# A last sum turned ahead in PSUM, two final transfers, and a later wait on GpSimd: a change to a two-layer gated cross-attention kernel

## Chip, cores and metric

The kernel runs on all 8 cores of one Trainium2 chip, as one program on eight slices of the batch; the cores exchange nothing. The metric is the device time of the slowest core in microseconds (us).

## What is computed

x holds 128 sequences of 64 tokens with 128 channels; each core has 16 sequences, that is 1024 tokens. Two layers follow each other, each an attention over a context of 64 tokens a sequence and a mixture of experts, each behind a layer norm and a gate:

```python
x = x + tanh(g_xattn[0]) * xattn_0(layernorm(x), ctx, ctx)   # 16 heads of 8
x = x + tanh(g_ffn[0])   * experts_0(layernorm(x))           # 32 experts of 64, a shared one, top 8 in 4 of 8 groups
x = x + tanh(g_xattn[1]) * xattn_1(layernorm(x), ctx, mask)  # 16 heads of 64
x = x + tanh(g_ffn[1])   * experts_1(layernorm(x))           # 8 experts of 512, top 2, gelu
```

The second experts end in, for each token, the sum over 8 experts of weight x (w2 @ hidden + b2).

## The kernel before

All activations of a core stay in SBUF: `x` is 128 partitions x 8 tiles of 128 tokens x 128 channels. Attention works on 4 pairs of tiles, the experts on 2 groups of 4 tiles (512 tokens). Every stage is a block: inside it each engine has a program of its own, written out by hand, and engines wait for each other on semaphores; all of them meet between blocks. Matmuls of the experts are made of three products of high and low parts (`_hi`, `_lo`); the low parts of weights are subtracted by GpSimd.

- `attention_0`. VectorE shifts and sums the softmax, ScalarE takes exponentials and copies out of PSUM, GpSimd divides the probabilities (`normalize(i, t)`, L461, for pair i and tile t) and makes the low parts of the first experts' weights in five chunks (`weights_low(k)`, L476), TensorE scores, turns (`turn`, L738), weighs (`weigh_values`, L753) and projects (`output`, L763). While the last pair is under way, the front of the first experts begins: VectorE finds the variance of tiles 0 to 3 (L69, semaphore `ln.variance_ready`), refines its inverse root (`refine`, L93, L95, L97) and writes z (`f0.normalize`, L107, semaphore `f0.z_ready`); TensorE turns z (L138); ScalarE, which ahead of it has the high part of the last weight chunk (L637), copies the high part and the whole (L143, L144); VectorE subtracts the low part (L148); TensorE makes the router's logits (L155), and only then the last pair's turning, weighing and output. VectorE's last step in the block is the choice of experts (to L249). For the last pair GpSimd's order is: wait for the third `variance_ready`, `weights_low(3)`, division of tile 0, division of tile 1 (lines 508 to 520).
- `experts_0`. 34 steps g (2 groups x 17). GpSimd makes the hidden values' low part in each of the steps 0 to 31 (L960), and beside it, as listed by hand, four pieces of the last weight chunk (`weights_low(part)`, L945, steps 2 to 5, read by the down products of the steps 7, 9, 12 and 14 onwards) and twelve pieces of attention weights (`attention_parts`, L953 and L955, steps 6 to 8 and 12 to 20). SP loads the last quarter of the attention weights once four pieces are made. In step 3 VectorE writes the second group's z (`f0.normalize`, L107), which TensorE turns in step 5 (L138).
- `attention_1`, which the change leaves alone.
- `experts_1`. For each group n and expert e, TensorE makes the up product, ScalarE gelu, ScalarE and VectorE the two parts, and `down_product` (L1596 to L1598) gathers the expert's output, channels x 512 tokens, in one of two banks of `out_e`. `combine(k)` on VectorE (k = 8n + e) adds the bias b2, multiplies by the token's weight (L1684) and adds that to `total` (L1688); the eighth raises `total_ready`. `turn_y(n)` on TensorE turns `total` back to tokens x channels in four transposes into the bank `turned` (L1586), `update(n)` on VectorE adds it to `x` with the gate (L1665, semaphore `x_new`), and SP sends the group's 256 KB out (L1578). For the last group this runs after all products:

```python
for g in range(N * C - LAG, N * C):       # TensorE
    down_product(g)
turn_y(N - 1)
...
for k in range(2 * E1 - 2, 2 * E1):       # VectorE
    combine(k)
update(N - 1)
```

## Time and profile before

| | |
|---|---|
| median of 3 runs (all) | 348.2 us (346.86, 348.2, 365.96) |
| the profiled execution | 347.77 us |
| its span on the slowest core, core 2 | 346.0 us |
| spans of cores 0 to 7 | 344.0, 342.6, 346.0, 345.4, 345.9, 343.9, 343.9, 344.7 us |
| mean granted TensorE clock of the cores | 0.970 to 0.972 |
| busy on core 2 | TensorE 308.0, VectorE 259.3, ScalarE 215.8, GpSimd 145.1 us |

One execution was profiled, and the span runs from a core's first to its last instruction; 1.8 us of the execution's time lie outside it. Times inside the span count from its start. PE is TensorE, PEld its weight loads, DVE VectorE, ACT ScalarE, POOL GpSimd, SP the engine that issues most transfers; a q behind the name is the engine's queue. A granted clock of 1.00 is 2.4 GHz and 0.50 is 1.2 GHz. An instruction's time includes what it stands still after it has started, and the end of one can lie up to 0.1 us behind the start of the next.

### The profile page before, as it was taken

The numbers are of one execution on the slowest core, as the hardware profiler recorded it, in microseconds if no ns is written. First come the engines' busy times: TensorE is split into PE (matmuls) and PEld (weight loads), VectorE is DVE, ScalarE is ACT, GpSimd is POOL, SyncE is SP. The second block draws the span as 40 slices with busy tenths as digits, with TensorE's granted clock in tenths as the row PEclk, the third lists the DMA queues.
The fourth block names the chain that finished last, engine by engine and source line by source line (L and its number), as shares of the span: only waits on it lengthen the run. The fifth ranks groups of instructions, "written<-read, shape, count | busy, mean of one in ns | idle before, by whom it ended". The sixth has DMA issues, their size and how long they took to land. (4 is left out here: it accounts for less than half of the span.)

```text
span 346.0 us, 7499 instructions; the slowest of 8 cores (342.6 to 346.0 us)
## 1 busy us (share of the span) xinstructions
PE 308.0 (89%) x2874; PEld 250.4 (72%) x2874; DVE 259.3 (75%) x532; ACT 215.8 (62%) x369; POOL 145.1 (42%) x127
## 2 busy tenths in 40 slices
PE   0769884798999999999989999989799999999994
PEld 0557663666886778787877988778577778888882
DVE  2767898758768657854788939889578998778876
ACT  1668875734664645455484774745698687878770
POOL 2279787205876998543445865545000000000000
PEclk9978999599999999999999999999999999999998
DMA  3760422000000200000422122100064000800000
GB/s 94 190 192 3 139 78 76 0 3 0 2 1 0 63 1 0 0 2 0 124 63 64 61 65 63 63 5 0 2 117 129 1 3 23 191 32 30 1 1 32
DMA packets 7572, 16.55 MB, mean 48 GB/s; under 512 B 2016, under 2 KB 2656, under 8 KB 7536
## 3 DMA queue, kind: packets, MB, share of 16 engines
q1 hardware_dynamic: 5952, 11.80, 12.5%
q0 software_dynamic: 1152, 4.19, 3.8%
q8 instruction: 23, 0.38, 0.4%
q10 hardware_dynamic: 432, 0.07, 0.1%
q14 instruction: 13, 0.11, 0.1%
HBM read 15.50 MB, written 0.56 MB: 46 GB/s over the span
## 5 line engine op out<-in xcount | busy, mean ns | idle before, releaser
L960 POOL TENSOR_TENSOR e_hidden_lo<-e_hidden,e_hidden_hi 128x512 fp32r<-128x512 f32 x32 | 41.6, 1303 | 32.4 <-ACT e_hidden_hi L984 32.4
L1678 DVE TENSOR_TENSOR e_hidden_lo<-e_active,e_hidden_hi 128x512 fp32r<-128x512 f32 x64 | 43.7, 690 | 13.4 <-ACT e_hidden_hi L1638 11.7
L1647 ACT ACTIVATE e_active<-work,b_sb 128x512 f32<-128x512 f32 x48 | 32.7, 686 | 13.5 <-PE work L1793 12.7
L1049 DVE TENSOR_TENSOR e_raised<-e_up,e_gated 128x512 f32<-128x512 f32 (+1 forms) x34 | 23.4, 689 | 20.7 <-PE e_up L869 15.0
L994 ACT ACTIVATE e_gated<-e_gate 128x512 f32<-128x512 f32 (+1 forms) x34 | 20.2, 595 | 22.2 <-PE e_gate L869 22.0
L1638 ACT ACTIVATE e_hidden_hi<-e_active 128x512 fp32r<-128x512 f32 x48 | 29.9, 623 | 0.0
L984 ACT ACTIVATE e_hidden_hi<-e_hidden 128x512 fp32r<-128x512 f32 x34 | 21.2, 627 | 13.8 <-DVE e_hidden L1031 13.6
L1337 ACT ACTIVATE a_probs<-a_probs 128x1024 f32<-128x1024 f32 x8 | 8.5, 1061 | 22.0 <-DVE a_probs L1224 22.0
L1031 DVE TENSOR_TENSOR e_hidden<-e_spread,e_raised 128x512 f32<-128x512 f32 x32 | 21.7, 680 | 0.0
L461 POOL TENSOR_TENSOR a_probs<-a_probs,a_rden 128x1024 f32<-128x1024 f32 x8 | 15.2, 1906 | 12.3 <-DVE a_rden L542 12.2
L1791 PE MATMUL work<-zT_hi,w_hi 128*128 128x512 f32 x48 | 19.4, 404 | 0.1
L1793 PE MATMUL work<-zT_hi,w_lo 128*128 128x512 f32 x48 | 18.9, 394 | 0.0
L1792 PE MATMUL work<-zT_lo,w_hi 128*128 128x512 f32 x48 | 18.9, 393 | 0.0
L1191 POOL TENSOR_TENSOR w_lo<-a_staging,w_hi 128x1024 fp32r<-128x1024 f32 x6 | 14.5, 2414 | 8.7 <-issue 8.7
L1172 POOL TENSOR_TENSOR a_probs<-a_probs,a_rden 128x512 f32<-128x512 f32 x14 | 14.2, 1038 | 4.4 <-DVE a_rden L1231 4.4
L726 PEld LDWEIGHTS a_scores<-a_ks,a_qm 32*128 32x128 f32 x256 | 10.0, 230 | 7.8 <-issue 4.4
L726 PE MATMUL a_scores<-a_ks,a_qm 32*128 32x64 f32 x256 | 11.1, 322 | 5.1 <-DVE a_probs L533 3.1
L531 DVE TENSOR_REDUCE a_top<-a_scores 128x16 f32<-128x1024 f32 x8 | 9.7, 1213 | 6.2 <-PE a_scores L726 6.2
L867 PE MATMUL e_gate<-zT_hi,w_hi 128*128 128x512 f32 (+1 forms) x34 | 14.0, 411 | 0.3 <-PEq L371 0.3
L738 PE MATMUL a_turned<-ident_sb,a_probs 128*128 128x128 f32 x64 | 11.3, 334 | 3.0 <-POOL a_probs L461 3.0
L886 PE MATMUL late<-e_hidden_hi,w_hi 128*128 128x512 f32 (+1 forms) x34 | 13.7, 404 | 0.0
L888 PE MATMUL late<-e_hidden_hi,w_lo 128*128 128x512 f32 (+1 forms) x34 | 13.4, 395 | 0.0
(273 smaller groups left out, 984.0 us busy)
## 6 DMA issues: line engine op xcount, KB each, us to landing
a_staging<-in_w_moe POOLq DMA_DIRECT2D x8, 512.0 KB, 3.9
e_spread<-f_rows SPq DMA_DIRECT2D x16, 256.0 KB, 6.2
fa_q<-in_w_attn SPq DMA_DIRECT2D x4, 512.0 KB, 6.3
kept_staging<-in_w_moe SPq DMA_DIRECT2D x3, 640.0 KB, 4.9
a_staging<-in_w_moe SPq DMA_DIRECT2D x2, 640.0 KB, 5.4
out<-x_sb SPq DMA_DIRECT2D x2, 256.0 KB, 2.0
x_sb<-in_x SPq DMA_DIRECT2D x1, 384.0 KB, 6.7
ctxT_sb<-in_ctxT SPq DMA_DIRECT2D x1, 384.0 KB, 7.3
```

Source lines behind the costliest of these rows:

```text
L726: last = pe.matmul(scores[:, g, t, half, b, :], q, ks[rows, i % 2, 2 * t + b, :], start=True, stop=True)
L960: pool.tensor_tensor(hidden_lo[:, g % RING, :], hidden[:, g % RING, :], hidden_hi[:, g % RING, :].bitcast(F32), ALU.subtract).then_inc(hid ...
L984: act.activation(hidden_hi[:, g % RING, :], hidden[:, g % RING, :], ACT.Copy, bias=0.0).then_inc(hidden_hi_ready, 1)
L994: act.activation(gated[0:m, g % 2, :], gate[0:m, g % 2, :], ACT.Silu, bias=0.0).then_inc(gated_ready, 1)
L1031: dve.tensor_tensor(hidden[:, g % RING, :], spread[:, j % 2, :], raised[:, g % 2, :], ALU.mult).then_inc(hidden_ready, 1)
L1049: dve.tensor_tensor(raised[0:m, g % 2, :], up[0:m, g % 2, :], gated[0:m, g % 2, :], ALU.mult).then_inc(raised_ready, 1)
L1638: act.activation(hidden_hi[:, g % RING, :], active[:, g % 4, :], ACT.Copy, bias=0.0).then_inc(hi_ready, 1)
L1647: act.activation(active[:, q % 4, :], up_bank(q), ACT.Gelu, bias=s.b1[:, q:q + 1]).then_inc(active_ready, 1)
L1678: dve.tensor_tensor(lo, active[:, g % 4, :], hi.bitcast(F32), ALU.subtract).then_inc(lo_ready, 1)
L1791: pe.matmul(up_bank(q), w_hi, z_hi, start=True, stop=False)
L1792: pe.matmul(up_bank(q), w_hi, z_lo, start=False, stop=False)
L1793: pe.matmul(up_bank(q), w_lo, z_hi, start=False, stop=True).then_inc(s.up_mm, 1)
```

## The change

Three places are edited.

In `attention_0`, for the last pair, GpSimd waits for `f0.z_ready` instead of the third `variance_ready`, divides tile 0 first, and makes `weights_low(3)` between the two divisions.

In `experts_0` the four pieces of weights go to the steps 3 to 6, the attention pieces to the steps 7, 8 and 12 to 21.

In `experts_1`, for the last group, `total` counts as ready after the seventh expert. TensorE then turns it with plain f32 matmuls against the identity, the first half of the tokens into the bank `turned`, the second into a bank of `work`, and leaves the sums open. VectorE makes the last expert's weighted part in two halves, without adding it to `total`; TensorE turns each half onto the same sums; VectorE updates `x` in two halves. SP sends the first half of the last 256 KB, ScalarE's queue the second.

```diff
@@ attention_0, GpSimd
             for i in range(N):
                 if i == N - 1:
-                    pool.wait_ge(s.ln.variance_ready, 3)
+                    pool.wait_ge(f0.z_ready, 1)
+                normalize(i, 0)
+                if i == N - 1:
                     weights_low(i)
-                normalize(i, 0)
@@ experts_0, GpSimd
-                if 2 <= g < 6:
-                    weights_low(g - 2)
-                if 6 <= g < 9:
-                    attention_parts(*fourths[g - 6])
-                if 12 <= g < 21:
-                    attention_parts(*fourths[g - 9])
+                if 3 <= g < 7:
+                    weights_low(g - 3)
+                if g in (7, 8):
+                    attention_parts(*fourths[g - 7])
+                if 12 <= g < 22:
+                    attention_parts(*fourths[g - 10])
@@ experts_1
+        LAST = N * E1 - 1
+        last_y = [turned[:, 0:2 * P], s.work[:, 2, 0:2 * P]]
+        last_part_ready, last_y_mm = sem("last_part_ready"), sem("last_y_mm")
@@ experts_1, SP
-            for n in range(N):
+            for n in range(N - 1):
                 sp.wait_ge(x_new, n + 1)
                 sp.dma_start(s.out[:, 4 * n:4 * n + 4, :], s.x[:, 4 * n:4 * n + 4, :]).then_inc(stored, 16)
-            sp.wait_ge(stored, 16 * N)
+            sp.wait_ge(x_new, N)
+            sp.dma_start(s.out[:, NT - 4:NT - 2, :], s.x[:, NT - 4:NT - 2, :]).then_inc(stored, 16)
+            sp.wait_ge(stored, 16 * (N + 1))
@@ experts_1, TensorE
+            def turn_total():
+
+                pe.wait_ge(total_ready, N)
+                for half in range(2):
+                    for t in range(2):
+                        at = slice((2 * half + t) * P, (2 * half + t + 1) * P)
+                        pe.matmul(last_y[half][:, t * P:(t + 1) * P], total[:, N - 1, at], s.ident[:, :],
+                                  start=(t == 0), stop=False, skip_group_check=True)
+
+            def turn_last_part():
+                for half in range(2):
+                    pe.wait_ge(last_part_ready, half + 1)
+                    for t in range(2):
+                        at = slice((2 * half + t) * P, (2 * half + t + 1) * P)
+                        last = pe.matmul(last_y[half][:, t * P:(t + 1) * P], part[:, LAST % 2, at], s.ident[:, :],
+                                         start=False, stop=True, skip_group_check=True)
+                    last.then_inc(last_y_mm, 1)
...
             for g in range(N * C - LAG, N * C):
                 down_product(g)
-            turn_y(N - 1)
+            turn_total()
+            turn_last_part()
@@ experts_1, ScalarE
+            act.wait_ge(x_new, N + 1)
+            act.dma_start(s.out[:, NT - 2:NT, :], s.x[:, NT - 2:NT, :]).then_inc(stored, 16)
@@ experts_1, VectorE
-                    if e == E1 - 1:
+                    if e == (E1 - 1 if n < N - 1 else E1 - 2):
                         add.then_inc(total_ready, 1)
+
+            def combine_last(half):
+                at = slice(half * 2 * P, (half + 1) * 2 * P)
+                if half == 0:
+                    dve.wait_ge(landed[E1 - 1], 16 * N)
+                    dve.wait_ge(down_mm, 4 * N * E1)
+                dve.scalar_tensor_tensor(out=part[:, LAST % 2, at], in0=out_e[:, LAST % 2, at], scalar=s.b2[:, E1 - 1:E1],
+                                         in1=spread[:, E1 - 1, at], op0=ALU.add, op1=ALU.mult).then_inc(last_part_ready, 1)
+
+            def update_last(half):
+                dve.wait_ge(last_y_mm, half + 1)
+                xt = s.x[:, NT - 4 + 2 * half:NT - 2 + 2 * half, :]
+                dve.scalar_tensor_tensor(out=xt, in0=last_y[half].rearrange("p (t c) -> p t c", t=2), scalar=s.gates[:, 3:4],
+                                         in1=xt, op0=ALU.mult, op1=ALU.add).then_inc(x_new, 1)
...
-            for k in range(2 * E1 - 2, 2 * E1):
-                combine(k)
-            update(N - 1)
+            combine(LAST - 1)
+            for half in range(2):
+                combine_last(half)
+            for half in range(2):
+                update_last(half)
```

## Rows read from the trace of the kernel before

**Rows 1.** Timeline of VectorE, 52 to 74 us: start us, duration us, line, out<-in

```profile
55.26 1.17 DVE L93 SCALAR_TENSOR_TENSOR ln_step<-ln_rstd 128x4 f32<-128x4 f32 x1
56.50 1.78 DVE L95 TENSOR_TENSOR ln_step<-ln_step,ln_var 128x4 f32<-128x4 f32 x1
...
58.60 1.11 DVE L107 TENSOR_SCALAR z<-x_sb,ln_moments,ln_rstd 128x128 f32<-128x128 f32 x4
...
71.12 0.29 DVE L249 TENSOR_TENSOR f_masked<-f_masked,f_total 128x128 f32<-128x128 f32 x1
```

**Rows 2.** Timeline of VectorE in the first experts, 78 to 86 us

```profile
78.67 0.15 DVE L93 SCALAR_TENSOR_TENSOR ln_step<-ln_rstd 128x4 f32<-128x4 f32 x1
78.90 0.17 DVE L95 TENSOR_TENSOR ln_step<-ln_step,ln_var 128x4 f32<-128x4 f32 x1
...
84.90 1.15 DVE L107 TENSOR_SCALAR z<-x_sb,ln_moments,ln_rstd 128x128 f32<-128x128 f32 x2
```

**Rows 3.** Timeline of GpSimd, 50 to 74 us

```profile
53.51 2.89 POOL L476 TENSOR_TENSOR w_lo<-a_staging,w_hi 128x1280 fp32r<-128x1280 f32 x1
56.36 1.91 POOL L461 TENSOR_TENSOR a_probs<-a_probs,a_rden 128x1024 f32<-128x1024 f32 x1
```

**Rows 4.** Stretch 59.7 to 69.9: busy us of the engines, granted clock, DMA share, GB/s

```profile
59.70:69.90 10.20, 8.14 (x44) 6.78 (x44) 7.07 (x24) 6.70 (x12) 1.90 (x1) 0.50 0.00 0
```

**Rows 5.** Timeline of TensorE, 46 to 74 us

```profile
50.59 1.09 PE L738 MATMUL a_turned<-ident_sb,a_probs 128*128 128x128 f32 x8 [0.67 <-POOL a_probs L461]
...
66.51 1.77 PE L753 MATMUL late<-a_probsT,a_vz 128*32 128x128 f32 x16
68.22 1.91 PE L738 MATMUL a_turned<-ident_sb,a_probs 128*128 128x128 f32 x8
...
73.44 0.47 PE L867 MATMUL e_gate<-zT_hi,w_hi 128*128 128x512 f32 x1 [0.32 <-PEq L371]
```

**Rows 6.** Timeline of GpSimd in the first experts, 78 to 125 us

```profile
84.86 0.86 POOL L945 TENSOR_TENSOR w_lo<-kept_staging,w_hi 128x320 fp32r<-128x320 f32 x1
```

**Rows 7.** Timeline of the end, all engines, from 338 us

```profile
339.93 0.69 DVE L1688 TENSOR_TENSOR e_total<-e_total,e_part 128x512 f32<-128x512 f32 x1
...
340.54 0.74 DVE L1684 SCALAR_TENSOR_TENSOR e_part<-e_out_e,b_sb,e_spread 128x512 f32<-128x512 f32 x1
...
342.12 0.66 PE L1586 MATMUL late<-ident_sb,e_total 128*128 128x128 f32 x4 [1.79 <-DVE e_total L1688]
...
343.59 0.34 SPq L1578 DMA_DIRECT2D out<-x_sb  x1
```

**Rows 8.** Timeline of ScalarE, 52 to 74 us

```profile
57.82 1.27 ACT L637 ACTIVATE w_hi<-kept_staging 128x1280 fp32r<-128x1280 f32 x1 [2.65 <-DMA kept_staging<-in_w_moe]
60.92 0.60 ACT L143 ACTIVATE zT_hi<-a_scores 128x512 fp32r<-128x512 f32 x1 [1.83 <-PE a_scores L138]
```

**Rows 9.** Timeline of TensorE on core 1, 60 to 68 us

```profile
65.41 1.54 PE L738 MATMUL a_turned<-ident_sb,a_probs 128*128 128x128 f32 x8
```

**Rows 10.** Timeline of TensorE in the first experts, 84 to 90 us

```profile
86.11 0.66 PE L138 MATMUL e_turned<-ident_sb,z 128*128 128x128 f32 x4 [0.92 <-DVE z L107]
```

**Rows 11.** Timelines of TensorE and its weight loads, 20 to 45 us

```profile
23.66 1.22 PE L712 MATMUL a_early<-a_v_in,ctxT_sb 128*128 128x128 f32 x4
...
43.99 0.71 PE L712 MATMUL a_early<-a_v_in,ctxT_sb 128*128 128x128 f32 x4
43.99 0.52 PEld L712 LDWEIGHTS a_early<-a_v_in,ctxT_sb 128*128 128x128 f32 x4
```

**Rows 12.** Timeline of VectorE, 73 to 74 us

```profile
73.94 0.48 DVE L1037 SCALAR_TENSOR_TENSOR x_sb<-late,gates_sb,x_sb 128x256 f32<-128x256 f32 x1
```

**Rows 13.** Transfers by line: queue, count, KB each, median us from issue to landing

```profile
out<-x_sb SPq DMA_DIRECT2D x2, 256.0 KB, 2.0
...
gates_sb<-in_g_ffn ACTq DMA_DIRECT2D x1, 1.0 KB, 6.6
```

**Rows 14.** The stretch of the last transfer's packets, 344.4 to 345.2 us

```profile
344.40:345.20 0.80, 0.00 (x0) 0.00 (x0) 0.00 (x0) 0.00 (x0) 0.00 (x0) 0.50 0.87 328
```

## The prediction

> **What bounds the kernel now.** I read the cores' spans and clock first, then three stretches in order of time: the hand-over from the first attention to the first experts (52 to 74 us), the step of the first experts in which the second group's z is made (83 to 87 us), and the last 8 us. Elsewhere the page has TensorE busy for nine tenths of most slices, and the change touches nothing there, so those stretches only move.
>
> In the first stretch the chain runs from VectorE to TensorE, ScalarE, VectorE and TensorE again. The reader is to see two tiny VectorE instructions on 128x4 values that take 1.17 and 1.78 us [rows 1], where the same two lines take 0.15 and 0.17 us later [rows 2]. The first ends at 56.43, just after GpSimd's subtraction of 53.51 ended (56.40); the second at 58.28, just after GpSimd's division of 56.36 ended (58.27) [rows 1, 3]. VectorE stood behind GpSimd, once for each. z, its turning, its parts and the logits follow, and TensorE runs most of this at the lower of its two clock levels (1.2 and 2.4 GHz): the granted clock is 0.50 from 59.7 to 69.9 us [rows 4]. The first experts' matmul starts at 73.44 [rows 5].
>
> In the second stretch the third and fourth of z's four instructions take 1.15 us together [rows 2], where all four took 1.11 before [rows 1]; GpSimd runs its subtraction L945 from 84.86 to 85.72 beside them [rows 6]. In the last stretch there is one chain without a branch: VectorE's last part and sum, TensorE's four turnings, VectorE's update, the transfer [rows 7].
>
> **Part A: GpSimd waits for z.** GpSimd's w_lo (2.89 us) and first division (1.91) are moved behind z and swapped. VectorE then runs L93, L95 and L97 at their free spacing of 0.23 to 0.24 us (78.67 to 78.90 [rows 2]): from 55.26, z starts at 55.26 + 3 x 0.24 = 55.98 in place of 58.60, that is 2.62 us earlier, and ends at 57.09. TensorE has turned it by about 58. But then ScalarE stands in the way: L637 waits for a load and ends at 57.82 + 1.27 = 59.09 [rows 8], and that load was released by an earlier subtraction, which doesn't move. The high part L143 starts at 60.92 today and then at about 59.0: 1.92 earlier, not 2.62. That is the first term.
>
> Queued behind the new wait are the division, the fourth chunk's w_lo and the second division. GpSimd starts at 57.1 and is through the first two at 57.1 + 1.91 + 2.89 = 61.9. The first division is done near 59.0, and TensorE reads it only behind the logits, which need L143's result of 59.0 and a VectorE step more. The second must be in when its turning comes, 68.22 - 1.92 = 66.3 [rows 5], so it may start as late as 64.4, with 2.5 us to spare. The w_lo chunk is read in the experts. So I cost the wait at nothing; were the cover gone, each us over it would cost a us. The subtraction now lies beside VectorE's low part, which has one operand in PSUM; the instructions that stood still here had both in SBUF.
>
> The clock is the open item. It rises during the second turning L738, behind the sixteen weighing matmuls L753 [rows 4, 5]. All of that now lies 1.92 us earlier. If the rise stays at 69.9, work that fills 1.92 us at the low clock and would have run at the high one comes ahead of it, and half of that, 0.96, is lost: A is -0.96. If the rise moves with the work, A is -1.92. If it comes ahead of the second turning, that takes 1.09 as at 50.6 [rows 5] in place of 1.91, with some 0.1 lost: A = -2.65. On core 1 it takes 1.54, 0.37 less than here [rows 9]; between ends that far apart I take that row, -0.37. **A = -1.92 - 0.37 = -2.29, bounds -0.96 and -2.65.**
>
> **Part B: GpSimd's chunks one step later.** L945 leaves the step in which z is made. Then z's last two instructions take half of 1.11, some 0.6 with the tail, in place of 1.15: z ends 0.56 earlier. TensorE stands idle for 0.92 us ahead of turning z at 86.11 [rows 10], so the whole 0.56 reaches it. The other subtraction, L960, stays where it is, and its delay with it. The chunks that move land on steps in which VectorE reads PSUM, and the products that read them lie four steps and more behind. One piece of the attention weights goes from step 8 to 12 and the last from 20 to 21; the load on SP's queue that waits for the fourth piece goes out one step later, and its users start one step later too. All that costs nothing while GpSimd has a gap in each step; a missed step would cost its 0.9 us once. **B = -0.56, bounds 0 and -0.6.**
>
> **Part C: the end.** Today the sum without the last part is complete at 339.93 + 0.69 = 340.62 and the transfer is issued at 343.59 [rows 7]. After the change, from 340.62 on (as if nothing ahead had moved):
> - TensorE starts on the sum 0.05 behind its releaser, as today: 340.67. An f32 matmul that adds its turning onto PSUM is not in this trace; the nearest row is the f32 matmul of 128x128 weights and 128 columns, two instructions each: four take 0.71 and their weight loads 0.52, so each further one (0.52 - 0.19)/3 = 0.11 with 0.19 for the last load alone [rows 11]. Eight matmuls are 16 instructions: the first half is complete after 12, at 340.67 + 0.71 + 8 x 0.11 = 342.26, the second after 16, at 342.70.
> - VectorE makes the last part meanwhile, two instructions on 256 columns of 0.48 [rows 12], from 340.54: 341.0 and 341.4, ahead of TensorE's need (341.5 and 342.0).
> - The updates, 0.48 each: 342.30 to 342.78, and 342.74 to 343.22. The first transfer goes out on SP at 342.8, the second on ScalarE's queue at 343.24, 0.35 ahead of today's.
> - A transfer of 256 KB lands 2.0 after its issue [rows 13]; its packets fill 0.8 us of that [rows 14]. Half as much takes 0.4 less, and the first transfer's packets are through just as the second's begin. It lands 1.6 after issue, at 344.84 against 345.6.
>
> **C = -0.76.** Bounds: at the low clock four such instructions take 1.22 [rows 11], the 16 then 3.5 in place of 2.03, and C = +0.7; without the 0.4 it is -0.35; no row makes it better than -0.8. I take the high clock, as TensorE has been dense until then.
>
> The Trainium skill's "DMA: Bandwidth & Descriptors", section "Issuing engines are not separate DMA queues", speaks against the second transfer: all queues run on the same 16 DMA engines, so another queue saves issue time alone. By that rule the split gains no bandwidth, and with nothing from it the sum would be 0.4 worse; the 0.4 here comes only from fewer bytes being left behind the last update.
>
> **Sum.** -2.29 - 0.56 - 0.76 = -3.61 us against the profiled execution's own 347.77: 344.2 us. The median of the three runs shown, 348.2, lies 0.4 above it. The time is that of the slowest core; core 4 ends 0.1 us ahead of core 2 and has the same waits, so no other core takes the lead.
>
> **Rivals.**
> - The clock rises no earlier (A = -0.96): -2.28, 345.5 us. For it: the trace doesn't show what else sets the moment. Against: on both cores it rises behind the weighing matmuls, which move.
> - The clock doesn't fall, since TensorE waits 2.6 us less ahead of turning z. VectorE's own chain to L249 (end 71.41 [rows 1], 1.92 earlier) then holds the block's end: A is -3.9 at best, in all 342.5 us. Against: an idle stretch of three us remains behind z's turning.
> - The change doesn't do what it says: the slow 128x4 instructions have another cause, A and B are nothing, C remains: 347.0 us. Against: both ends match GpSimd's within 0.03 us.
> - Slower: ScalarE's queue lands late. At the kernel's start 1 KB took 6.6 us on it [rows 13]. The second half is issued at 343.24 - 2.85 = 340.39; if it lands over 5.2 us later the end lies behind today's, and at 6.6 it is 1.4 behind: 349.2 us. Against: at the end the queues are empty.
> - Turning by matmul is dear: at four times the transposes, four of which take 0.66 [rows 7], the eight take 5.3 us, 3.2 more than counted: 347.4 us. The Trainium skill's "TensorE: Matmul & The Clock Gate", section "Terms", has transpose mode four times faster for f32. The f32 rows, two instructions to a matmul, don't bear out a factor of four.
>
> **How the numbers follow.** Forecast 0.58 (its own range 343.2 to 345.0), clock no earlier 0.20, no fall 0.11, other cause 0.05, late landing 0.03, dear turning 0.03. 344.2 is the time of the likeliest. The range of 342.5 to 346.0 takes in the first three and most of C's bounds, and leaves some 0.15 out. A measurement of this kernel tells about 2% (7.0 us) from no change, and no case alone goes past that: faster by over 2% 0.03, within 0.95, slower 0.02.
>
> **What would show it.** In the new profile: L93 and L95 of the hand-over at 0.15 to 0.17 us, z at about 56.0, GpSimd's division behind z; L143 right behind L637; an earlier rise of the clock and a shorter second L738; the first experts' matmul near 71.1; the second group's z without a third slow instruction and TensorE's idle ahead of its turning near 0.4; at the end 16 turning instructions in some 2 us, the last part ready before TensorE asks for it, and the last landing 4.2 us after the sum without the last part. It is wrong if L143 is held by something else than L637, if the clock's rise lies elsewhere, or if the second transfer lands more than 2.0 us after its issue.

## The result, and the profile after

The changed kernel takes 344.23 us (median of 7 runs, 343.61 to 345.64), the kernel before 348.09 beside it: a ratio of 0.9898, 95% interval 0.9883 to 0.9914. That is 3.9 us faster by the medians and 3.55 by the ratio, and "no change" by the bound of 2%. The ratio leaves out one execution of the kernel before, of 365.96 us, that fell in the chip's slower state. The forecast was 344.2 in a range of 342.5 to 346.0. The profiled execution took 343.99; its slowest core is core 4, with a span of 342.2, where core 2 had 346.0 before.

The program behind the changed lines is longer, so line numbers move: L637 is now L638, L738 is L739, L753 is L754, L867 is L868; in runs with added lines they move again.

**The hand-over** from the first attention to the first experts. VectorE's timeline of the new kernel, core 4 (start us, duration us, engine, line, operation, out<-in):

```profile
55.52 0.16 DVE L93 SCALAR_TENSOR_TENSOR ln_step<-ln_rstd 128x4 f32<-128x4 f32 x1
55.75 0.16 DVE L95 TENSOR_TENSOR ln_step<-ln_step,ln_var 128x4 f32<-128x4 f32 x1
...
56.23 1.11 DVE L107 TENSOR_SCALAR z<-x_sb,ln_moments,ln_rstd 128x128 f32<-128x128 f32 x4
59.70 0.69 DVE L148 TENSOR_TENSOR zT_lo<-a_scores,zT_hi 128x512 fp32r<-128x512 f32 x1 [2.35 <-ACT zT L144]
...
63.13 1.19 DVE L175 TENSOR_TENSOR larger<-f_groups 128x256 f32<-128x256 f32 x1
64.25 0.41 DVE L176 TENSOR_TENSOR equal<-f_groups 128x256 f32<-128x256 f32 x1
```

The two instructions that took 1.17 and 1.78 us [rows 1] take 0.16 each, and z follows L93 by 0.71 us in place of 3.34. GpSimd's timeline of the same core shows what stood there before, now behind z and in the new order:

```profile
50.75 2.92 POOL L476 TENSOR_TENSOR w_lo<-kept_staging,w_hi 128x1280 fp32r<-128x1280 f32 x1
57.42 1.91 POOL L461 TENSOR_TENSOR a_probs<-a_probs,a_rden 128x1024 f32<-128x1024 f32 x1 [3.76 <-DVE z L107]
59.29 2.90 POOL L476 TENSOR_TENSOR w_lo<-a_staging,w_hi 128x1280 fp32r<-128x1280 f32 x1
62.14 1.90 POOL L461 TENSOR_TENSOR a_probs<-a_probs,a_rden 128x1024 f32<-128x1024 f32 x1
```

ScalarE, same core. The reader is to see that the high part L143 starts where the weights' L638 ends, and what L638 waited for:

```profile
57.42 1.27 ACT L638 ACTIVATE w_hi<-kept_staging 128x1280 fp32r<-128x1280 f32 x1 [2.00 <-DMA kept_staging<-in_w_moe]
58.60 0.58 ACT L143 ACTIVATE zT_hi<-a_scores 128x512 fp32r<-128x512 f32 x1
```

TensorE, same core, and under it the stretches 63 to 66.5 and 66.5 to 70 us (busy us of the engines, granted clock, DMA share, GB/s):

```profile
60.54 1.89 PE L155 MATMUL a_scores<-f_router,zT 128*128 128x32 f32 x8 [2.48 <-DVE zT_lo L148]
62.24 1.95 PE L739 MATMUL a_turned<-ident_sb,a_probs 128*128 128x128 f32 x8
64.17 1.77 PE L754 MATMUL late<-a_probsT,a_vz 128*32 128x128 f32 x16
65.88 1.51 PE L739 MATMUL a_turned<-ident_sb,a_probs 128*128 128x128 f32 x8
...
70.70 0.47 PE L868 MATMUL e_gate<-zT_hi,w_hi 128*128 128x512 f32 x1 [0.32 <-PEq L371]
```

```profile
63.00:66.50 3.50, 3.50 (x25) 2.63 (x24) 3.05 (x8) 3.23 (x7) 1.04 (x1) 0.50 0.00 0
66.50:70.00 3.50, 2.97 (x52) 2.46 (x51) 2.42 (x18) 1.57 (x4) 0.00 (x0) 0.96 0.02 5
```

The higher level is back at some 66.8 (a mean of 0.96 leaves 0.3 us of the second stretch at 0.50), where it was granted from 69.9 on before [rows 4]. That is during the second turning L739, which takes 1.51 in place of 1.91 [rows 5]. The low stretch lasts 6.8 us on each of the eight cores, where it lasted 10.2 on each before. The first experts' matmul starts at 70.70 in place of 73.44.

**The second group's z.** Timelines of VectorE and TensorE, core 4: all four instructions of z take 2.09 us together, where the last two alone took 1.15 [rows 2], and TensorE's idle time ahead of turning it is 0.37 in place of 0.92 [rows 10].

```profile
80.68 2.09 DVE L107 TENSOR_SCALAR z<-x_sb,ln_moments,ln_rstd 128x128 f32<-128x128 f32 x4
```

```profile
82.83 0.65 PE L138 MATMUL e_turned<-ident_sb,z 128*128 128x128 f32 x4 [0.37 <-DVE z L107]
```

**The end.** All engines of core 4, the answer to [rows 7]:

```profile
336.53 0.69 DVE L1715 TENSOR_TENSOR e_total<-e_total,e_part 128x512 f32<-128x512 f32 x1
...
337.14 0.87 DVE L1724 SCALAR_TENSOR_TENSOR e_part<-e_out_e,b_sb,e_spread 128x256 f32<-128x256 f32 x2
...
337.27 0.71 PE L1612 MATMUL late<-ident_sb,e_total 128*128 128x128 f32 x4 [0.34 <-DVE e_total L1715]
...
337.82 0.61 PE L1612 MATMUL work<-ident_sb,e_total 128*128 128x128 f32 x4
...
338.27 0.61 PE L1620 MATMUL late<-ident_sb,e_part 128*128 128x128 f32 x4
...
338.72 0.61 PE L1620 MATMUL work<-ident_sb,e_part 128*128 128x128 f32 x4
338.92 0.48 DVE L1730 SCALAR_TENSOR_TENSOR x_sb<-late,gates_sb,x_sb 128x256 f32<-128x256 f32 x1 [0.91 <-PE late L1620]
339.37 0.48 DVE L1730 SCALAR_TENSOR_TENSOR x_sb<-work,gates_sb,x_sb 128x256 f32<-128x256 f32 x1
339.43 0.34 SPq L1584 DMA_DIRECT2D out<-x_sb  x1
339.88 0.36 ACTq L1685 DMA_DIRECT2D out<-x_sb  x1
```

The sum without the last part is complete at 337.22 (336.53 + 0.69), the second transfer goes out 2.66 later (2.97 before), and the span ends at 342.18, that is 4.96 behind the sum in place of 345.99 - 340.62 = 5.37. The DMA list (KB of one, median us from issue to landing) has the two halves:

```profile
out<-x_sb SPq DMA_DIRECT2D x1, 256.0 KB, 2.0
out<-x_sb SPq DMA_DIRECT2D x1, 128.0 KB, 1.8
out<-x_sb ACTq DMA_DIRECT2D x1, 128.0 KB, 1.9
```

**The span by stages.** One table serves the experiments as well (e4, e7, e8, e9 and e11 are told at their places). It is worked out from the starts of five groups of TensorE's timeline on all eight cores of each profiled execution, and holds the mean of the eight, in us: the first turning of z (L138), the first experts' first matmul, the three later turnings of z, the end of the last down product, the end of the span.

| kernel | to 1st z | to experts | to 2nd z | to 3rd z | to 4th z | to last product | to the end | span |
|---|---|---|---|---|---|---|---|---|
| before | 58.68 | 13.53 | 12.68 | 142.84 | 33.01 | 78.10 | 5.70 | 344.55 |
| changed | 55.57 | 13.34 | 12.13 | 142.93 | 33.04 | 78.11 | 5.30 | 340.41 |
| e1, wait alone | 56.13 | 13.43 | 12.69 | 142.85 | 33.04 | 78.12 | 5.67 | 341.93 |
| e2, chunks alone | 58.95 | 13.60 | 12.13 | 143.12 | 33.03 | 78.11 | 5.72 | 344.65 |
| e3, end alone | 58.55 | 13.58 | 12.68 | 143.02 | 33.06 | 78.11 | 5.32 | 344.32 |
| e5, kept busy | 56.17 | 12.66 | 12.13 | 142.79 | 33.43 | 78.11 | 5.35 | 340.65 |
| e6, high part first | 55.57 | 12.90 | 12.13 | 143.02 | 33.01 | 78.10 | 5.21 | 339.95 |
| e10, three fills | 54.89 | 12.93 | 12.13 | 143.18 | 32.99 | 78.11 | 5.27 | 339.50 |
| e12, without chunks | 55.64 | 13.29 | 12.68 | 142.93 | 33.00 | 78.11 | 5.21 | 340.86 |

Part B's column (to 2nd z) is the same to 0.04 us on every core of a kernel; the first and the fourth column scatter from core to core by some 3 us and some 1 us. The time is that of the slowest core, so it carries that scatter. For effects under a us the mean of a run's eight spans is the better measure, and it is given below beside the time, as a mean over the runs with its standard error: 344.66 +- 0.07 before, 340.85 +- 0.16 for the changed kernel, 3.81 less. The series come from several chips. Beside e5 to e8 the kernel before has 344.41 +- 0.13, beside e9 to e11 344.57 +- 0.12, and there e11, the changed kernel again, has 341.04 +- 0.24, 3.5 less. So a difference of 0.2 to 0.3 us between series of different chips tells nothing.

### The profile page after: what moved, and what is told of

It reads as the page before. It is cut to its first block and busy times, and to the rows that moved or that the text cites. A ratio compares the mean times of both kernels' runs of the same rounds, so it can differ in the third digit from the quotient of the medians.

```text
span 342.2 us, 7524 instructions; the slowest of 8 cores (338.5 to 342.2 us)
## 1 busy us (share of the span) xinstructions
PE 308.7 (90%) x2886; PEld 251.2 (73%) x2886; DVE 256.2 (75%) x533; ACT 215.8 (63%) x369; POOL 145.1 (42%) x127
## 5 line engine op out<-in xcount | busy, mean ns | idle before, releaser
L461 POOL TENSOR_TENSOR a_probs<-a_probs,a_rden 128x1024 f32<-128x1024 f32 x8 | 15.2, 1902 | 10.2 <-DVE a_rden L543 6.4
L868 PE MATMUL e_gate<-zT_hi,w_hi 128*128 128x512 f32 (+1 forms) x34 | 14.0, 411 | 0.3 <-PEq L371 0.3
L739 PE MATMUL a_turned<-ident_sb,a_probs 128*128 128x128 f32 x64 | 10.9, 325 | 3.1 <-POOL a_probs L461 3.1
L897 PE MATMUL e_spread<-weightsT,pick 128*128 128x512 f32 x32 | 13.2, 413 | 0.3 <-DVE e_hidden L1032 0.2
```

## Experiments

**e1, part A alone.** The kernel before with GpSimd's wait and order alone:

```diff
-                    pool.wait_ge(s.ln.variance_ready, 3)
-                    weights_low(i)
+                    pool.wait_ge(f0.z_ready, 1)
                 normalize(i, 0)
+                if i == N - 1:
+                    weights_low(i)
```

> Kernel before with part A alone (GpSimd waits for z, divides first). Theory: VectorE's L93 and L95 of the hand-over take 0.16 us instead of 1.17 and 1.78, the high part starts right behind ScalarE's L637, the clock rises some 3 us earlier than 69.9, the first experts' matmul starts 2.3 to 3.0 us earlier than 73.44; the time falls by 2.3 to 3.0 us (345.1 to 345.8 against 348.1). Rival: what was won in the hand-over is partly given back at a later wait (a transfer that is not moved), and the whole change gains only with part B: the time falls by less than 1.5 us.

344.84 us against 348.13, ratio 0.9917 (0.9894 to 0.9940); mean of the spans 341.65 +- 0.23, 3.0 less. L93 and L95 take 0.16 us, and the second group's z keeps its 2.66. Part A is the whole change but for some 0.8 us, and worth more than the 2.29 forecast; nothing of it is given back for want of part B, as the rival had it.

**e2, part B alone.** The kernel before with the new list of chunks:

```diff
-                if 2 <= g < 6:
-                    weights_low(g - 2)
+                if 3 <= g < 7:
+                    weights_low(g - 3)
...
```

> Kernel before with part B alone (weight chunks one step of the first experts later). Theory: z of the second group takes 2.1 instead of 2.66 us, TensorE's idle ahead of turning it falls from 0.92 to 0.37, and the time falls by 0.5 us, 0.15%, at the edge of what five rounds tell. Rival: GpSimd, one chunk longer behind, holds a low part of the hidden values, and the step gives the 0.5 us back: no change, and a wait of TensorE on GpSimd in the steps 7 to 10 that was not there.

348.50 us, ratio 1.0015 (0.9998 to 1.0032); mean of the spans 344.37 +- 0.10, 0.29 less. The gain is in the trace, on the core of [rows 10]:

```profile
83.95 2.10 DVE L107 TENSOR_SCALAR z<-x_sb,ln_moments,ln_rstd 128x128 f32<-128x128 f32 x4
```

```profile
86.11 0.65 PE L138 MATMUL e_turned<-ident_sb,z 128*128 128x128 f32 x4 [0.36 <-DVE z L107]
```

On all eight cores it is 12.12 to 12.15 us from the experts' first matmul to this turning, where it was 12.67 to 12.70. In the time nothing of it is left. The rival's wait isn't there: on none of the eight cores does TensorE wait for GpSimd between 73 and 176 us, neither before nor here. The fourth column is 0.28 longer here, but over the cores of the kernels in the table it runs from 142.3 to 144.1, also where nothing in that stretch is changed, so one execution doesn't tell a loss from scatter. That is what the last experiment is for.

**e3, part C alone.** The kernel before with the new end (the part of the change's diff in `experts_1`):

```diff
-            turn_y(N - 1)
+            turn_total()
+            turn_last_part()
...
```

> Kernel before with part C alone (the end). Theory as read from the trace after the change: from the sum without the last part to the end of the span 4.96 us instead of 5.37, that is -0.4 us, 0.1%. The prediction's term was -0.76. Rival: the low clock that the kernel before has from its last microsecond on reaches the 16 turning instructions here, and they take up to 3.5 us in place of 2.0: the time rises by 0.7 to 1.1 us.

347.43 us, ratio 0.9982 (0.9967 to 0.9997); mean of the spans 344.02 +- 0.13, 0.64 less. The tail is 5.32 us in place of 5.70, the same 0.4 as in the changed kernel. The three parts add up: 3.01 + 0.29 + 0.64 = 3.94 of the mean span, and 3.81 together, with an error of some 0.3 on the sum. The rival's low clock doesn't come: TensorE's granted clock falls only behind the last turning, from 344 us on.

**e4, the old order behind the new wait.** The changed kernel with GpSimd making `w_lo` ahead of the first division again:

```diff
                 if i == N - 1:
                     pool.wait_ge(f0.z_ready, 1)
+                    weights_low(i)
                 normalize(i, 0)
-                if i == N - 1:
-                    weights_low(i)
```

> The changed kernel with GpSimd's old order behind the new wait (weight chunk first, then the division). Theory: only the wait matters, as the division has 3 us of cover: it ends at about 62.1 instead of 59.3, its turning starts at 62.24 behind the logits, the second division ends at 64.0 as now; no change within 0.3 us of the changed kernel (3.5 us below the kernel before). Rival: the swap matters, the first division then stands in front of its turning, and the experts start 1 us or more later: 2.5 us below the kernel before or less.

344.29 us, ratio 0.9912 (0.9880 to 0.9943); mean of the spans 340.68 +- 0.10. The exchange is worth nothing: on core 6 the two divisions now end at 59.64 + 3.76 = 63.40, and TensorE's second turning starts at 65.34, with 1.9 us to spare. The first division has less: over the cores it ends 0.1 to 1.0 us ahead of its turning, so the old order uses up nearly all of its cover.

**e5, TensorE kept busy in the hand-over.** Fourteen matmuls that nothing reads, four ahead of turning z and ten behind it, so that the clock need not fall:

```diff
+            keep_busy(4)     # 128x512 matmuls into a bank that is free
             f0.turn_z(pe, 0, front)
             ...
+            keep_busy(10)
             f0.logits(pe, 0, front)
```

> The changed kernel with 14 extra matmuls of 512 columns that nobody reads, into an idle PSUM bank: 4 ahead of turning z, 10 between that and the logits, where TensorE idles 0.97 and 2.48 us. Theory: the clock falls in the hand-over because TensorE idles there; with the filler it stays at 1.00, L155 takes 0.97 in place of 1.89, L739 1.09 in place of 1.95, and the experts start up to 1.1 us earlier (from there VectorE's choice of experts, whose end lay 1.1 us before TensorE's, holds the block): 0.6 to 1.1 us below the changed kernel. Rival: the low clock there costs nothing beyond what other waits cost anyway, or the clock falls all the same: no change.

344.10 us, ratio 0.9892 (0.9871 to 0.9912); mean of the spans 340.15 +- 0.17, 0.7 less than the changed kernel's 340.85, of which 0.25 is the chip's (344.41 in place of 344.66 for the kernel before). On five of the eight cores the granted clock stays at 1.00 through the hand-over; stretches of core 4, and its TensorE:

```profile
58.00:61.00 3.00, 1.85 (x14) 1.42 (x14) 1.94 (x3) 2.33 (x4) 2.53 (x1) 1.00 0.00 0
61.00:64.00 3.00, 2.17 (x28) 1.74 (x26) 2.76 (x8) 2.95 (x6) 1.91 (x1) 1.00 0.00 0
64.00:67.00 3.00, 2.38 (x41) 1.81 (x39) 2.55 (x16) 2.06 (x6) 0.00 (x0) 1.00 0.03 5
```

```profile
62.61 1.03 PE L760 MATMUL late<-a_probsT,a_vz 128*32 128x128 f32 x16 [0.83 <-ACT a_probsT L621]
63.57 1.09 PE L745 MATMUL a_turned<-ident_sb,a_probs 128*128 128x128 f32 x8
...
68.73 0.47 PE L876 MATMUL e_gate<-zT_hi,w_hi 128*128 128x512 f32 x1 [0.89 <-PEq L371]
```

With the clock up, the sixteen weighing matmuls take 1.03 in place of 1.77 and the second turning 1.09 in place of 1.51. TensorE then waits 0.83 us for ScalarE's copy out of PSUM (L621), and 0.89 at the block's end, which VectorE's chain sets (its L249 ends at 68.36). The way from the turning of z to the experts shrinks by 0.68 us in the mean (12.66 against 13.34), not by the 1.16 that TensorE gains in these two groups. Over the cores it is 12.28 or 12.29 on three of the five, 12.96 and 13.00 on the two (4 and 6) on which the load ahead of L638 came late, and 12.78 to 12.85 on the three whose clock fell all the same, from some 63 us on. The forecast of 0.6 to 1.1 us is missed in the time, which is the changed kernel's: the two slowest cores of the profiled execution (0 and 3) are among the three whose clock fell, and they reach the turning of z last, at 57.3.

**e6, the high part ahead of the weights.** The changed kernel with ScalarE's L143 and L144 issued ahead of L638, which waits for the load:

```diff
-            weights_high(N)
             f0.high_part(act, 0, front)
+            weights_high(N)
```

> The changed kernel with ScalarE's high part of z ahead of its high part of the last weight chunk. Theory: ScalarE's wait for that chunk holds z's high part; the high part starts right behind the turning of z, at 58.1 instead of 58.6, and the experts start 0.4 to 0.6 us earlier: 0.3 to 0.6 us below the changed kernel. Rival: z's own chain is the limit and ScalarE stands in nobody's way: no change, or later by the 1.2 us of the chunk if that now comes in front of the router's scores.

344.18 us, ratio 0.9900 (0.9882 to 0.9917); mean of the spans 340.35 +- 0.21, 0.5 less (0.25 of it again the chip's). The forecast 0.3 to 0.6 us don't show in the time. L143 now waits for the turning of z alone and starts 1.86 us behind z's first instruction (56.02), where it took 2.37 (56.23 to 58.60) in the changed kernel:

```profile
57.88 0.60 ACT L143 ACTIVATE zT_hi<-a_scores 128x512 fp32r<-128x512 f32 x1 [2.68 <-PE a_scores L138]
58.38 0.59 ACT L144 ACTIVATE zT<-a_scores 128x512 f32<-128x512 f32 x1
58.85 1.27 ACT L638 ACTIVATE w_hi<-kept_staging 128x1280 fp32r<-128x1280 f32 x1
```

On all eight cores L143 now starts 2.58 us behind L93, where it took 3.08 to 3.96. So ScalarE's wait for the load did hold L143, as forecast, and cost 0.44 us in the mean on the way to the experts (13.34 to 12.90).

**e7, one last transfer.** The changed kernel with the last 256 KB sent by SP behind the second update:

```diff
-            sp.wait_ge(x_new, N)
-            sp.dma_start(s.out[:, NT - 4:NT - 2, :], s.x[:, NT - 4:NT - 2, :]).then_inc(stored, 16)
+            sp.wait_ge(x_new, N + 1)
+            sp.dma_start(s.out[:, NT - 4:NT, :], s.x[:, NT - 4:NT, :]).then_inc(stored, 16)
...
```

> The changed kernel with one last transfer of 256 KB behind both updates on SP instead of two of 128 KB on two queues. Theory from the trace after the change: the split is worth 0.1 us, since the second 128 KB still take 1.9 us from issue to landing: the landing comes 2.0 us after the issue, and the end of the span 0.1 us later. The prediction's term: half the bytes save 0.4 us, so the end comes 0.4 us later. Both lie within the noise of the times; the trace's distance from the last update to the end of the span decides (2.33 us with two transfers).

346.05 us, ratio 0.9941 (0.9917 to 0.9965), and 341.27 +- 0.25 in the mean of the spans. But the tail is only 0.1 longer: on core 0 the issue is at 342.06 and the span ends at 344.46, 2.40 later, against 342.18 - 339.88 = 2.30 for the second half above. Over the eight cores the last stretch of the table is 5.36, against 5.30 in the changed kernel and 5.21 in e6 and e12, which have the split as well. In the profiled execution the rest is not the transfer's: two of the eight cores, the slowest two, spent 1.5 us more between the third and the fourth z, of which more below; the other executions have no trace. For the split itself the trace decides: some 0.1.

**e8, e5 and e6 together.** The changed kernel with both edits:

```diff
-            weights_high(N)
             f0.high_part(act, 0, front)
+            weights_high(N)
@@ TensorE
+            keep_busy(4)
             f0.turn_z(pe, 0, front)
...
+            keep_busy(10)
             f0.logits(pe, 0, front)
```

> The changed kernel with the fillers and with ScalarE's high part first together. Theory: the gains add up as far as VectorE's chain allows, which moves with the high part: 1.0 to 1.6 us below the changed kernel, 4.5 to 5.2 below the kernel before. Rival: with the clock up, one of the two is covered by the other, and no more than the better one alone is left, 1.1 us or less below the changed kernel.

344.82 us, ratio 0.9911 (0.9892 to 0.9930); mean of the spans 340.58 +- 0.30. The forecast gain of 1.0 to 1.6 us didn't come: the time is 0.6 above the changed kernel's. From the turning of z to the experts it is 12.27 to 12.30 on every core, the best of all. But on three cores the clock falls behind it, in the first experts; core 6, stretches:

```profile
64.00:67.50 3.50, 1.89 (x38) 1.45 (x36) 2.64 (x20) 0.60 (x2) 0.00 (x0) 1.00 0.00 0
67.50:71.00 3.50, 3.50 (x11) 2.64 (x12) 2.54 (x12) 0.60 (x1) 0.00 (x0) 0.51 0.00 0
```

There the experts' matmuls take 0.63 us in place of 0.40, and the next column is 13.70 to 13.72 in place of 12.13. Ahead of it TensorE waits at the block's end, 1.10 us on this core. But it waits 1.10 to 1.12 on all eight cores, and five of them keep the clock there, so the wait alone doesn't decide it; what does isn't shown. Three cores (4, 6 and 7) also spent 1.5 us more between the third and the fourth z.

**e9, the start kept busy; e10, three places; e11, the changed kernel beside them.** The runs so far suggest that what is left between the changed kernel and a faster one is the slowest core, and its scatter lies ahead of the hand-over and between the third and the fourth z. A fill is a matmul that nothing reads, and `fill(bank, n)` issues n of them. e9 adds eight fills in the first attention, e10 adds e6 and twelve fills ahead of the second attention's last product:

```diff
             project_q(0)
+            fill(scores[:, 1, 0, :, :, :].rearrange("p h b j -> p (h b j)"), 3)   # 128x256 f32
             for i in range(N):
+                if i == 1:
+                    fill(late[:, 0:2 * P], 5)
                 score(i, 0)
@@ e10 also, attention_1
             pe.wait_ge(x_new, N - 1)
+            for _ in range(12):
+                pe.matmul(turned, s.w_hi[:, 0:P], s.zT_hi[:, 0, 0:2 * P], start=True, stop=True)
             output(N - 1)
```

> The changed kernel with eight matmuls more on TensorE that only fill its idle time in the first attention: three of 128x256 f32 ahead of the first scores (it is idle for 2.02 us there) and five ahead of the second pair's scores (idle for 2.74 us); nothing reads what they write. Theory: the time is that of the slowest core, and a core is slow by what lies ahead of the hand-over: in the changed kernel's profile the turning of z starts between 54.45 and 57.40 us on the eight cores, and the two cores on which it is last (56.62 and 57.40) have the two longest spans (341.9 and 342.2). TensorE runs at its lower level in that stretch on all cores, until 25 to 29 us; kept busy it gets the higher level sooner, the turning of z starts 0.5 to 1.5 us earlier in the mean of the cores (55.6 today), and the time falls by 0.5 to 1.0 below the changed kernel's 344.2. Rival: that stretch is set by the first loads (TensorE's first matmul starts at 6.66 us on the fastest core and at 8.16 on the slowest) and by VectorE's softmax; then the turning of z moves by less than 0.3 and the time stays within 0.3 of 344.2.

> The kernel before this one, with ScalarE making the high part of zT ahead of its weights chunk, and with twelve matmuls of 128x256 that fill TensorE's idle time (1.65 us) ahead of the second attention's last product; nothing reads what they write. Theory: each removes what makes single cores slow. From the turning of z to the first experts' matmul 12.9 us in place of 13.34 in the mean of the cores; from the third turning of z to the fourth 33.05 us on every core, where two cores of the run with one last transfer and two of the run with the old order took 34.57 to 34.61 at the lower clock level; the time 1.0 to 2.0 below the changed kernel's 344.2, if the filled start gives what it should. Rival: the lower level comes at another place in the place of this one, as it did when both fills of the hand-over were tried together, and the time is within 0.5 of 344.2.

> The changed kernel unaltered, on the same chip and against the same runs of the kernel before as the two above, so that the three can be compared: 344.2 us within 0.4, a ratio of 0.990.

| kernel | time | ratio to before (348.01) | mean of the spans |
|---|---|---|---|
| e11, changed kernel again | 344.72 | 0.9907 (0.9878 to 0.9935) | 341.04 +- 0.24 |
| e9 | 343.75 | 0.9869 (0.9842 to 0.9897) | 340.06 +- 0.10 |
| e10 | 342.99 | 0.9858 (0.9832 to 0.9885) | 339.61 +- 0.17 |

e10 is the fastest of all, 1.7 us under the changed kernel on the same chip and 5.0 under the kernel before; its interval and the changed kernel's still meet at their edges, the means of the spans are 1.4 apart with an error of 0.3. At the start it is the clock, by the durations: the first scores, 32 matmuls, take 1.12 us on e10's core 0, behind the fills, and 1.99 on the changed kernel's core 4:

```profile
9.94 1.96 PE L702 MATMUL a_scores<-ctxT_sb,ident_sb 128*128 128x256 f32 x6
12.18 1.12 PE L731 MATMUL a_scores<-a_ks,a_qm 32*128 32x64 f32 x32 [0.27 <-ACT a_qm L604]
```

```profile
12.58 1.99 PE L727 MATMUL a_scores<-a_ks,a_qm 32*128 32x64 f32 x32 [2.02 <-ACT a_qm L604]
```

The factor is that of the turnings L739 between the two levels (1.95 and 1.09). The granted clock doesn't bear it out, as it reads 1.00 at 12 to 14 us in both; it reads 0.50 in the changed kernel only from 19 to 22 us on, until 26 to 29. So the cause is inferred here. The first turning of z starts at 55.17 in e9 and 54.89 in e10 in the mean, against 55.57 and 56.04 in the two profiles of the changed kernel, 0.4 to 1.2 earlier.

The fills have a price behind them. On the three slowest cores of e10 (0, 1 and 2) the low stretch in the hand-over lasts 10.2 us again in place of 6.8, and from the turning of z to the experts they take 13.58 to 13.67 us; the other five take 12.26 to 12.93. So the mean of 12.93 in the table is not e6's 12.90 over again, which was 12.69 to 13.07 on every core. In e9 four cores have the long stretch, and take 13.70 to 14.07. Without these fills it is rarer: 3 of the 48 cores profiled for the changed kernel, e4, e6, e7, e11 and e12.

Between the third and the fourth z e10 takes 32.97 to 33.01 us on all eight cores. In e11 one core took 34.59, and it is the slowest, 345.0: behind an idle 1.66 us its output matmuls of 128x256 take 0.41 where 0.28 is usual.

```profile
243.19 0.44 PE L1455 MATMUL late<-a_o_hi,attn_hi 128*128 128x256 f32 x1 [1.66 <-DVE a_o_lo L1237]
243.43 0.42 PE L1456 MATMUL late<-a_o_lo,attn_hi 128*128 128x256 f32 x1
```

That idle time is 1.6 to 1.7 us on every core of every kernel without the fill, and only 10 of those 104 profiled cores fall there (in e4, e5, e7, e8 and e11). In e9, without it, none does (32.98 to 33.08). So it isn't shown that e10's twelve fills, which leave 0.13 us of the idle time, changed anything in its runs.

**e12, the changed kernel without part B.**

```diff
-                if 3 <= g < 7:
-                    weights_low(g - 3)
+                if 2 <= g < 6:
+                    weights_low(g - 2)
...
```

> The changed kernel with GpSimd's chunks back in their old steps: it has the wait for z and the new end, but not part B. Part B alone took 0.55 us out of the stretch in which the second group's z is made, on every core, and yet gave nothing in the time of the slowest core; the mean of the eight spans fell by 0.29 us. Theory: B is a real gain of half a us that the slowest core's own scatter hides; then from the first experts' matmul to the second turning of z it takes 12.68 us again, the mean of the eight spans comes out 0.3 to 0.6 above the changed kernel's (340.85 and 341.04 in its two series), and the time 0 to 0.8 above 344.2 to 344.7. Rival: what B takes out of that stretch comes back behind it (the chunks that land a step later hold up the products that read them); then the mean of the spans stays within 0.15 of the changed kernel's.

345.06 us, ratio 0.9921 (0.9902 to 0.9941); mean of the spans 341.41 +- 0.21, that is 0.4 to 0.6 above the two series of the changed kernel. The column is 12.68 again and the fourth column unchanged (142.93). This speaks for the theory that B's half us is real and stays; its size in the mean span (0.29 +- 0.12 alone, 0.4 to 0.6 here) is known to some 0.3 only in this pair.

## Why the prediction was right or wrong

**The result** is the forecast's, but by luck in part: two terms of the sum were mis-sized, and their errors offset each other. On the profiled slowest cores: experts' first matmul -2.74 (A; forecast -2.29), then -0.54 to the second z (B; -0.56), -0.12 to the sum without the last part (not forecast; the fourth column's scatter), -0.41 to the span's end (C; -0.76): -3.81, from 346.0 to 342.2. "No other core takes the lead" failed as well: the slowest core is now core 4, and core 2 ends at 339.3, as it reached the turning of z 5.1 us earlier than before, 2.6 of them by part A and the rest by scatter.

**A, the mechanism: right.** z follows L93 by 2.63 us less, forecast 2.62; L638 then holds L143, as e6 shows; nothing behind GpSimd's wait is late (second division done at 64.04, turned at 65.88; e4 has as much to spare). The low part L148 takes 0.69 beside GpSimd's subtraction, as argued. The Trainium skill's "SBUF — State Buffer", section "SBUF: two separate sides", has VectorE and GpSimd contend for one port pair, an exclusive lock that whichever starts first keeps for its whole instruction; for VectorE it names instructions with two inputs in SBUF among those concerned. The trace agrees (1.17 and 1.78 us beside GpSimd, 0.16 without it).

**A, the first term: mis-sized.** "The high part L143 starts at 60.92 today and then at about 59.0: 1.92 earlier" took the load ahead of L637 as core 2 had it. GpSimd's subtraction that releases this load ends 1.84 to 1.86 us ahead of L93 on every core, so it is a fixed point. From its end to the start of L637 it was 4.41 on core 2, but 3.9 to 4.5 over the cores of before, and 3.75 on core 4 after. From L93 to L143 all eight cores took 5.65 or 5.66 before; after, the slowest core takes 3.08 and the eight 3.08 to 3.96, 3.47 in the mean. So the term is -2.58 on the slowest core and -2.19 in the mean, in place of -1.92. The cap, L143 held by the load that L637 waits for, was the right one; its place was read from a core on which the load came late, and no bound was put on it.

**A, the clock: right in direction, its size right on this core.** From L143 to the experts it is 12.10 in place of 12.52, -0.42 against -0.37; the second turning takes 1.51, forecast 1.54 from core 1 [rows 9]. That is the longest of the eight, which take 1.09 to 1.51; in their mean L143 to the experts shrinks by 0.62 us (12.38 to 11.76), so to meet -0.37 on core 4 was luck. -2.58 - 0.42 makes -3.00; core 4 reached L93 0.26 later than core 2 did, hence -2.74. The rival "the clock rises no earlier" falls with the rise at 66.8. "The clock doesn't fall" didn't happen by itself; e5 forced it, and ScalarE's L621, VectorE's chain and, on two cores, the late load left 0.7 us of it in the mean.

**B: right in the trace, not shown in the time.** -0.55 on every core, but the slowest core's time showed nothing of it in e2; in the mean of the spans e2 gives 0.3 and e12 0.4 to 0.6.

**C: the first half right, the second mis-sized.** Sixteen instructions take 2.06 us (337.27 to 339.33), forecast 2.03; the last part is ready by 338.01, ahead of its use at 338.27; the second issue is 0.31 earlier, forecast 0.35. "Half as much takes 0.4 less" failed: 128 KB land 1.9 after issue and not 1.6, so the split is worth 0.1 (e7: 2.40 against 2.30). On two of the eight cores the second half even took 2.2 and 2.3, over the 2.0 that the prediction named as a sign of being wrong. The two halves' data move from 340.2 to 341.2, in slices of 0.2 us with a gap between them:

```profile
340.40:340.60 0.20, 0.00 (x0) 0.00 (x0) 0.00 (x0) 0.00 (x0) 0.00 (x0) 1.00 1.07 358
340.60:340.80 0.20, 0.00 (x0) 0.00 (x0) 0.00 (x0) 0.00 (x0) 0.00 (x0) 1.00 0.50 154
340.80:341.00 0.20, 0.00 (x0) 0.00 (x0) 0.00 (x0) 0.00 (x0) 0.00 (x0) 1.00 0.99 343
341.00:341.20 0.20, 0.00 (x0) 0.00 (x0) 0.00 (x0) 0.00 (x0) 0.00 (x0) 1.00 0.80 266
```

By these slices they are through some 1.3 us after the second issue, against some 1.6 before (345.2, [rows 14], against 343.59); but the landing is reported only some 0.6 later (0.4 before), and most of the gain is lost there. The Trainium skill's "DMA: Bandwidth & Descriptors", section "Issuing engines are not separate DMA queues", says that starting transfers on several engines saves only the time to issue them. The trace agrees to within 0.1 us: C by that rule is -0.36, and -0.41 was measured, where -0.76 was taken. What the time behind the last data is made of wasn't tried.

The two rivals on C fall: ScalarE's queue lands in 1.9, not 5.2 or more, and turning by f32 matmul is not dear. By four times the transposes of [rows 7] the eight would have taken 5.3 us; they took 2.06.

## What to carry to other kernels

When a cap in the sum is the landing of a transfer, read it on every core and give it that spread as a bound; here the chain from L93 to L143 repeated to 0.01 us over the cores before, the landing to 0.5 before and 0.9 after. On eight cores the time is the slowest core's, so measure half a us in the column of the trace that it belongs to and in the mean of the spans, and look for the next gain in the columns that scatter. Fills that keep TensorE's clock up took 1.0 us off the mean of the spans at the start (e9 against e11) and some 0.5 in the hand-over (e5). With the fills at the start, and with those of the hand-over beside e6 (e8), the clock was low for longer, or anew, on some cores behind them; so read the clock of every core again after each.

## What the runs showed of the hardware

- The clock's low stretch moves. With the hand-over filled and the high part first (e8), it came back in the first experts on three cores (granted 0.51, matmuls 0.63 in place of 0.40, column +1.6 us). With the start filled, it lasted 10.2 in place of 6.8 us in the hand-over on four cores of e9 and three of e10. In the second attention it hit single cores behind 1.66 us of idle time (column +1.5 us), while most cores kept the clock behind the same idle time.
- The landing of the smaller transfer is not in proportion to its bytes: 2.0 us for 256 KB, 1.8 and 1.9 for 128 KB.
- Another VectorE instruction is slow beside GpSimd, before and after the change. L175 takes 0.43 us ahead of the second experts, where GpSimd is idle. Beside the second division it took 0.97 before, and takes 1.19 with the division at 62.14 to 64.04; both times it ends 0.28 behind the division.

```profile
65.47 0.97 DVE L175 TENSOR_TENSOR larger<-f_groups 128x256 f32<-128x256 f32 x1
```

VectorE had 1.1 us to spare there (its L249 ends at 69.29, TensorE's last product of the block at 70.38), so it cost nothing.
